# Second aggregation pass of a graph kernel: 768 instead of 640 tiles from the edge matrix, in narrower units, with the low parts in the bank of the high parts

**Profile.** How to read it: one execution, slowest core, us unless ns; L and a number is a source line. 1 busy time by engine, 2 the same in 40 slices (tenths; PEclk the granted TensorE clock), 3 DMA queues, 4 the chain that set the end, 5 groups by cost and what they waited for, 6 DMA issues and landing times. The chain is left out here.

```text
span 19579.3 us, 194556 instructions
## 1 busy us (share of the span) xinstructions
PE 9620.8 (49%) x45542; PEld 6078.7 (31%) x45542; DVE 7202.0 (37%) x21456; ACT 1842.0 (9%) x1460; POOL 10213.0 (52%) x10674
## 2 busy tenths in 40 slices
PE   4444467775555554545554555555555555012224
PEld 1222222222333333333433333333333333012124
DVE  3334322222112123444444444445444444133336
ACT  3333320000000000000000000000000000000000
POOL 4444435554555553555554555554555554666662
PEclk6666667777766666777776777777777777555567
DMA  4545434443555554000001000001000000111111
GB/s 140 178 157 176 160 109 129 128 127 111 188 187 161 186 189 129 16 15 16 17 17 17 15 16 16 16 16 18 15 16 16 16 16 14 34 36 42 39 44 40
DMA packets 1184266, 1456.14 MB, mean 74 GB/s; under 512 B 415346, under 2 KB 627476, under 8 KB 1183509
## 3 DMA queue, kind: packets, MB, share of 16 engines
q10 hardware_dynamic: 580528, 1135.23, 16.7%
q0 software_dynamic: 338944, 197.81, 6.4%
q1 hardware_dynamic: 264038, 116.58, 2.6%
HBM read 1129.74 MB, written 319.05 MB: 74 GB/s over the span
## 5 line engine op out<-in xcount | busy, mean ns | idle before, releaser
L774 POOL DMA_INDIRECT work<-tab_sp,idx x4992 | 4716.5, 945 | 4256.7 <-DMA idx<-in_src_tile 2448.7
L965 PE MATMUL ps<-work 128*128 128x192 f32 x9984 | 2769.2, 417 | 3273.1 <-DVE work L1625 1887.9
L965 PEld LDWEIGHTS ps<-work 128*128 128x128 f32 x9984 | 2038.0, 236 | 3929.6 <-issue 3777.2
L1850 DVE TENSOR_TENSOR work<-work,ps 128x192 f32 x4992 | 1758.7, 352 | 4017.1 <-remote 2119.1
L950 PE MATMUL ps<-work,wk 128*32 128x144 f32 x10080 | 1982.9, 347 | 673.4 <-issue 670.2
L774 POOL DMA_INDIRECT work<-tab_gcn,idx x1664 | 1587.3, 954 | 1271.6 <-PE ps L861 698.4
L888 PE MATMUL ps<-nodes,work 128*96 128x384 bf16 (+1 forms) x6664 | 1990.2, 422 | 484.1 <-issue 287.5
L774 POOL DMA_INDIRECT work<-tab_att,idx x1664 | 1644.3, 988 | 1044.7 <-issue 514.9
L1703 DVE TENSOR_TENSOR big<-big,ps 32x12 f32 (+2 forms) x3936 | 618.4, 157 | 3582.1 <-issue 1339.0
L774 POOL DMA_INDIRECT work<-in_x,idx x1248 | 1219.4, 977 | 1327.1 <-PE ps L861 921.5
L950 PEld LDWEIGHTS ps<-work,wk 128*32 128x32 f32 x10080 | 1212.4, 131 | 1367.7 <-issue 1137.3
(11 more groups left out here) (235 smaller groups left out, 5695.0 us busy)
## 6 DMA issues: line engine op xcount, KB each, us to landing
nodes<-counts_d ACTq DMA_DIRECT2D x468, 1056.0 KB
counts_d<-nodes ACTq DMA_DIRECT2D x104, 2376.0 KB
nodes<-counts_d ACTq DMA_DIRECT2D x144, 1320.0 KB
work<-counts_d ACTq DMA_DIRECT2D x117, 1056.0 KB
work<-tab_sp,idx POOLq DMA_INDIRECT x4992
work<-basis_d SPq DMA_DIRECT2D x312, 160.0 KB
work<-edge_rows SPq DMA_DIRECT2D x112, 320.0 KB
edge_rows<-work ACTq DMA_DIRECT2D x104, 320.0 KB
```

Source lines behind the costliest of these rows:

```text
L774: pool.indirect_dma_start(out=rows(p, r)[:, t, 0:ROW[p]], out_offset=None, in_=TABLE[p], in_offset=bass.IndirectOffsetOnAxis(ap=idx[:, r, ...
L965: last = nc.tensor.matmul(moment_place(t), u0[:, s % 2, t % SUB, :], vb[:, t % AHEAD, :, :].rearrange("p k j -> p (k j)"), start=True, sto ...
L1850: v.tensor_tensor(to, to, got, ALU.add).then_inc(mom_added.sem, 1)
```

**Timings so far.**

| | us |
|---|---|
| median of 3 runs | 19554.5 (19545.62 to 19581.2) |
| profiled execution, its own time | 19580.99 |
| its span in the trace | 19579.3 |
| PE busy / weight loads | 9620.8 (49%) / 6078.7 (31%) |
| DVE busy | 7202.0 (37%) |
| ACT busy | 1842.0 (9%) |
| POOL busy | 10213.0 (52%) |

**Computes.**

```python
def _gin_conv(x, src, dst, W_a, b_a, W_b, b_b):
    agg = jax.ops.segment_sum(x[src], dst, num_segments=N)
    h = agg + x
    h = jax.nn.relu(h @ W_a + b_a)
    return h @ W_b + b_b
h = jax.nn.relu(_gin_conv(x, src, dst, W1, b1, W2, b2))     # pass "gin1", 32 features
out = _gin_conv(h, src, dst, W3, b3, W4, b4)                # pass "gin2", 64 features
x = _layernorm(x + out)
```

**Patch.** gin2 takes 768 tiles from the matrix instead of 640, in 24 units of 32 tiles (384 columns) instead of 16 units of 40 (480 columns). The near tiles fall to 896, in 56 halves of 16. The loop has two turns of 12 units instead of eight of two; a turn has 108 chunks and 112 groups of four near tiles. The product of the low parts goes into rows 0 to 63 of the bank of the high parts and accumulates there (the first product, of `high_mid`, starts the bank, and for the last block the order is turned, so that `high_mid` also ends it). VectorE then has one add of 128 rows for each dense tile in place of one of 128 rows and one of 64. The other passes keep their sizes.

```diff
--- before.py
+++ after.py
@@ -56,10 +56,10 @@
 LINEAR = ["gin1", "gin2", "gcn1", "gcn2"]
 LW = 12
 DT = 832
-DENSE = {"gin1": 416, "gin2": 640, "gcn1": DT, "gcn2": DT}
-UNIT = {"gin1": 32, "gin2": 40, "gcn1": 32, "gcn2": 32}
-NEAR_TURNS = {"gin1": 13, "gin2": 8, "gcn1": 13, "gcn2": 13}
-UPT = 2
+DENSE = {"gin1": 416, "gin2": 768, "gcn1": DT, "gcn2": DT}
+UNIT = {"gin1": 32, "gin2": 32, "gcn1": 32, "gcn2": 32}
+NEAR_TURNS = {"gin1": 13, "gin2": 2, "gcn1": 13, "gcn2": 13}
+UPT = {"gin2": 12, "gcn1": 2, "gcn2": 2}
 PIECES = {"gin1": 2, "gin2": 2, "gcn1": 3, "gcn2": 3}
 STEPS = 8
 SPLIT1 = 3 * C + 1
@@ -364,7 +364,7 @@
         built = Signal(sem("built"), {"gin1": DT}, lead=4, wide={})
         evicted = Signal(sem("evicted"), {"gin1": DT}, lead=2, wide={})
         units = {p: DENSE[p] // UNIT[p] for p in UNIT}
-        adds = {p: UNIT[p] * (2 if p == "gin2" else 1) for p in UNIT}
+        adds = {p: UNIT[p] for p in UNIT}
         piece_used = Signal(sem("piece_used"), {p: units[p] * NCH for p in UNIT}, lead=3, wide={})
         unit_added = Signal(sem("unit_added"), {p: units[p] * adds[p] for p in UNIT}, lead=2 * max(adds.values()), wide={})
         src_in = sem("src_in")
@@ -507,8 +507,8 @@
 
             hpt = near_halves(p) // NEAR_TURNS[p]
             steps, left = [], [(j, s) for j in range(hpt) for s in range(SUBS)]
-            for c in range(UPT * NCH):
-                upto = (c + 1) * hpt * SUBS // (UPT * NCH)
+            for c in range(UPT[p] * NCH):
+                upto = (c + 1) * hpt * SUBS // (UPT[p] * NCH)
                 steps.append((divmod(c, NCH), [left.pop(0) for _ in range(upto - (hpt * SUBS - len(left)))]))
             return hpt, steps
 
@@ -883,9 +883,10 @@
                     if t >= NT:
                         continue
                     got = piece(p, r)[:, :, hi * OCT * LW:(hi + 1) * OCT * LW]
-                    for part, m, bank, at_ in sides:
+                    for part, m, bank, at_ in sides if t < NT - 1 else sides[::-1]:
                         to = ps[0:m, bank, at_:at_ + UNIT[p] * LW].rearrange("p (g n) -> p g n", g=groups)
-                        last = nc.tensor.matmul(to, part[:, t, 0:m], got, start=(t == 0), stop=(t == NT - 1))
+                        last = nc.tensor.matmul(to, part[:, t, 0:m], got, start=(t == 0 and m == sides[0][1]),
+                                                stop=(t == NT - 1 and m == sides[0][1]))
                 last.then_inc(piece_used.sem, 1)
 
             def near_gin1(p):
@@ -923,11 +924,11 @@
                 pe.wait_ge(parts_ready, list(UNIT).index(p) + 1)
                 with pe.Fori(0, NEAR_TURNS[p]) as i:
                     for c, ((u, ch), subs_) in enumerate(steps):
-                        unit, r = UPT * i + u, c % npr
+                        unit, r = UPT[p] * i + u, c % npr
                         if ch == 0:
                             hold(pe, "pe", unit_added.sem, unit_added.done(p, adds[p] * (unit - 1) - 1))
-                        sides = [(high_mid, P, 2 * u, 0), (low, HID, 2 * u + 1, 0)] if p == "gin2" else [(parts3g, 3 * C, u, 0)]
-                        piece_product(p, ch, r, (UPT * NCH // npr) * i + (c // npr + 1 + n_in[r]), sides)
+                        sides = [(high_mid, P, u % 2, 0), (low, HID, u % 2, 0)] if p == "gin2" else [(parts3g, 3 * C, u % 2, 0)]
+                        piece_product(p, ch, r, (UPT[p] * NCH // npr) * i + (c // npr + 1 + n_in[r]), sides)
                         for j, s in subs_:
                             k, h, rr = hpt * i + j, j % 2, j % RING
                             if s == 0:
@@ -1270,11 +1271,11 @@
 
                 groups, npr = UNIT[p] // OCT, PIECES[p]
                 with act.Fori(0, NEAR_TURNS[p]) as i:
-                    for c in range(UPT * NCH):
+                    for c in range(UPT[p] * NCH):
                         u, ch = divmod(c, NCH)
-                        hold(act, "act", piece_used.sem, piece_used.done(p, UPT * NCH * i + (c - npr)))
+                        hold(act, "act", piece_used.sem, piece_used.done(p, UPT[p] * NCH * i + (c - npr)))
                         act.dma_start(piece(p, c % npr),
-                                      counts_d[bass.ds((UPT * i + u) * groups, groups), ch, :, :]
+                                      counts_d[bass.ds((UPT[p] * i + u) * groups, groups), ch, :, :]
                                       .rearrange("g p n -> p g n")).then_inc(piece_in[c % npr], 16)
 
             def copy_turned_rows(p):
@@ -1777,15 +1778,15 @@
                 def add_octs(unit, u, octs, n_added):
 
                     dve.wait_ge(added.sem, added.done(p, n_added - 1))
-                    add_unit(p, unit, [(P, 2 * u, 0), (HID, 2 * u + 1, 0)] if p == "gin2" else [(3 * C, u, 0)], octs)
+                    add_unit(p, unit, [(P if p == "gin2" else 3 * C, u % 2, 0)], octs)
                     dve.wait_ge(unit_added.sem, unit_added.done(
-                        p, adds[p] * unit + adds[p] // UNIT[p] * OCT * (octs[-1] + 1) - 1))
+                        p, adds[p] * unit + OCT * (octs[-1] + 1) - 1))
 
                 def turn_(i, first=False):
                     n_added = 0
                     for (u, ch), subs_ in steps:
                         if 1 <= ch <= UNIT[p] // OCT and not (first and u == 0):
-                            add_octs(UPT * i + (u - 1), (u - 1) % UPT, [ch - 1], SUB * (SUBS * hpt * i + n_added))
+                            add_octs(UPT[p] * i + (u - 1), (u - 1) % UPT[p], [ch - 1], SUB * (SUBS * hpt * i + n_added))
                         for j, s in subs_:
                             k = hpt * i + j
                             add_near(p, k, s, firsts_from(k * G + (s * SUB + DENSE[p]), SUB))
@@ -1798,7 +1799,7 @@
                 turn_(0, first=True)
                 with dve.Fori(1, turns) as i:
                     turn_(i)
-                add_octs(UPT * turns - 1, UPT - 1, list(range(UNIT[p] // OCT)), added.events(p))
+                add_octs(UPT[p] * turns - 1, UPT[p] - 1, list(range(UNIT[p] // OCT)), added.events(p))
 
             def split_rows(p):
```

**Predicted.** The prediction took PE with its waits for DVE, not the gathers, to set the second pass: products 1390 + gathered tiles 152 + idle 215 = 1,757 us, 43 us less, so 19,510 us, range 19,320 to 19,680.

**Outcome.** Change in run time: +3.0%.

| | before | after |
|---|---|---|
| median, us | 19540.43 (10 runs) | 20100.25 (9 runs) |
| lowest to highest, us | 19493.42 to 19585.3 | 20056.19 to 20262.64 |
| profiled execution, us | 19580.99 | 20106.53 |
| span of the trace, us | 19579.3 | 20104.8 |
| first to last gather of gin2, us | 2742.8 to 4504.6 | 2740.4 to 4947.1 |

The ratio after to before is 1.0297, 95% interval 1.0271 to 1.0323: 3% slower, 560 us by the medians. The forecast was 19,510 us.

What follows compares the result with a forecast made beforehand.

Steps and rivals of the forecast that it cites:

- The step on the clock: Second pass: a quarter of the products at the low clock falls to an eighth, since PE should idle less.
- The term of the products: Second pass: 4,704 dense products instead of 3,136 take 1,390 us, against 1130 us before; 1,490 us at the same clock mix.
- The length of one product: Second pass: a pair of 384-column products takes about 0.89 us at the low clock or 0.55 us at the high one.
- the strongest slower case: Second pass: DVE's late adds and the low clock stay; 1490 + 152 + 350, about 190 us more, 19,745 us; slower 0.32.
- The gathered tiles' products: Second pass: 128 of 1,024 gathers removed, an eighth of these products' 174 us, leaving 152 us.
- The idle time: Second pass: PE's idle time falls from about 500 us to about 215 us.
- The gain from fewer adds on VectorE: Second pass: 512 of 1,280 dense adds removed, 80 to 32 per unit, helping cut PE's idle time to about 215 us.
- fewer gathered tiles beside each product: Second pass: 22 products come with one group of four gathered tiles instead of 1.8, helping cut idle to about 215 us.

**Why the prediction was wrong.**

The prediction said 19,510 us, within 19,320 to 19,680, and faster by 43 us. The time was 20,100 us, slower by 560 us.

**The main cause.** TensorE's clock stayed at the low one of its two levels (1.2 GHz) for nearly the whole second pass, 0.51 of full speed against 0.78 before. Nearly all of the 4,704 products, of 384 columns and in turns between 128-column and 64-column weights, took 0.445 us each, where they take 0.275 us at the high clock. With nothing altered but the width, 480 columns instead of 384 (and so larger pieces), the clock of the pass was 0.85 and the kernel took 1.0138 of before instead of 1.0297, some 300 us less, although it did a quarter more work in each product. With nothing altered but the order of the products in a chunk, eleven of one side and then eleven of the other, the changed kernel took 19,496 us, 0.9983 of before (0.9963 to 1.0003), at clock 0.78: this takes back all that the change had lost. It removes two things at once, the low clock and the time between the products. And with nothing but units of 32 tiles, and the loop of two turns that comes with them, on the kernel before, the clock fell to 0.50 and the time rose by 1.14% (0.84 to 1.44).

**The step on the clock failed.** The prediction took a quarter of the products at the low clock today and let that share fall to an eighth, because TensorE would idle less. TensorE did idle less, 65 us of the pass instead of 497, and the clock still fell to half. The products at the high and at the low clock in the trace before were read as a matter of pauses alone. But they showed only that the clock came back between pauses with pairs of 480 columns; whether it would with pairs of 384 was a question of its own. It hardly ever did. In the changed kernel the clock was low for 640 us of uninterrupted products (3020 to 3660 us), then high for about 20 us; after a pause at about 3680 us it fell and was not granted again up to the pass's end, 1,400 us on, with PE busy from end to end of most windows. What set the few moments at which it rose stays open. The Trainium skill says in "TensorE: Matmul & The Clock Gate", section "What's actually happening", that the gate follows how busy the PE has been recently and that activity releases the throttle. By the PE's busy time the traces disagree, and it is the traces that count: 80 us of PE busy from end to end stood at 0.50 with 384 columns in turns, and at 1.00 with 480. A busy row in the profile is not enough to forecast the clock.

**The term of the products was mis-sized by it.** Forecast 1,390 us, and 1,490 us at worst with today's mix of clocks. Measured 2258 - 215 = 2,043 us (all of PE's busy time, less that of the gathered tiles). The length of one product was right: 0.89 us for a pair at the low clock was both estimated and found. The range failed since the strongest slower case took today's mix of clocks for the worst, where all at the low clock gives 4,704 x 0.445 = 2,093 us. That case, all products slow, was within reach of the same rows and was not reckoned. Even the slower case that was reckoned, 19,745 us, lay outside the range, with a chance of 0.32 on slower.

**The other terms.** The gathered tiles' products were put at 152 us and took 215, again the clock (256 ns each; 211 ns in the run with 480 columns at clock 0.85). The idle time was put at 215 us and was 65. These two and the products give 2043 + 215 + 65 = 2,323 us for the pass, against 1,757 forecast and 1,801 before.

**The gain from fewer adds on VectorE was overrated.** The prediction laid TensorE's pauses to VectorE's adds and had the idle time fall to less than half. With the shared bank alone, on the kernel before, so one add in place of two and the clock as before (0.79), idle time went from 497 to 430 us, and the kernel took 19,461 us, 0.9973 of before (0.9947 to 0.9998). The prediction also counted on fewer gathered tiles beside each product; but where the changed kernel's clock came back, TensorE was idle for 327 us (480 columns) and for 614 us (ordered by side), not for 215. In the changed kernel itself the idle time went for another reason: with TensorE at half clock the others wait for it, VectorE's adds of gathered tiles for 925 us. The narrow units alone did the same with two adds for each tile, 73 us idle at clock 0.50.

**What the change was worth with the clock aside.** Ordered by side, and so with less time between the products too, 768 dense tiles took 1,766 us for the pass, against 1,801 with 640 tiles in turns; the kernel as a whole took the same as before (0.9983, 0.9963 to 1.0003). PE was idle for 614 us of the pass. The profile puts 129 us of that down to the pieces and most of the rest to TensorE's own issue, and VectorE's waits to TensorE or to what it calls remote. What stands behind those was not tried.

**What to carry to other kernels.**

Before making a stream of products narrower, look at whether the clock comes back within it after a pause, and reckon one case with every product at the low clock. Keep products of the same side together, with weights of the same number of columns from the same tile: here changing between the 128-column and the 64-column side at each product left 0.11 us in every one, and with products of 384 columns the clock stayed low nearly throughout. A full PE row beside a granted clock of 0.5 (80 us of 80 busy here) is TensorE at half speed and not a sign that the stage is well fed.

**What the runs showed of the hardware that was not expected.**

- TensorE busy without a break for 80 us at a granted clock of 0.50 (384 columns, weights of 128 and 64 columns in turns), and at 1.00 in the same loop and the same window with 480 columns.
- The same pairs of 384 columns ran at either level: PE was fully busy at 0.50 from 3020 to 3660 us and fully busy at 1.00 from 3670 to 3680 us. Both falls came with a pause of PE; the two rises came without any.
- Doing more work was faster: 480 columns with 96 of them unused took 2,089 us for the pass, and 384 columns took 2,323 us.
